# Two graph layers over 32 batches: another order of the TensorE groups within a batch

## What was changed

Within a batch, K3 and Q3 go ahead of V2 and V3; the X transposes go ahead of the G groups by one or two places, two of them standing before G0; and the next batch's K0 goes ahead of G3. The places where K is doubled over the partitions, where the last batch does its L groups and where it stores follow.

```diff
 ORDER = (
-    ("L", 0, -2), ("L", 1, -2), ("K", 2, 0), ("L", 2, -2), ("Q", 2, 0), ("L", 3, -2), ("V", 2, 0), ("V", 3, 0),
-    ("K", 3, 0), ("Q", 3, 0), ("G", 0, -1), ("X", 0, 1), ("G", 1, -1), ("X", 1, 1), ("G", 2, -1), ("X", 2, 1),
-    ("X", 3, 1), ("G", 3, -1), ("K", 0, 1), ("Q", 0, 1), ("V", 0, 1), ("V", 1, 1), ("K", 1, 1), ("Q", 1, 1),
+    ("L", 0, -2), ("L", 1, -2), ("K", 2, 0), ("L", 2, -2), ("Q", 2, 0), ("L", 3, -2), ("K", 3, 0), ("Q", 3, 0),
+    ("V", 2, 0), ("V", 3, 0), ("X", 0, 1), ("X", 1, 1), ("G", 0, -1), ("X", 2, 1), ("G", 1, -1), ("X", 3, 1),
+    ("G", 2, -1), ("K", 0, 1), ("G", 3, -1), ("Q", 0, 1), ("V", 0, 1), ("V", 1, 1), ("K", 1, 1), ("Q", 1, 1),
 )
...
-K_DOUBLE = {6: (2, 0), 15: (3, 0), 25: (0, 1), 31: (1, 1)}
+K_DOUBLE = {6: (2, 0), 13: (3, 0), 24: (0, 1), 31: (1, 1)}
 STORE = {2: 0, 4: 1, 7: 2, 9: 3}
-LAST_STORE = {25: 0, 30: 1}
+LAST_STORE = {26: 0, 31: 1}
...
-INSTEAD = {("K", 0, 1): ("L", 0, -1), ("V", 1, 1): ("L", 1, -1)}
+INSTEAD = {("Q", 0, 1): ("L", 0, -1), ("K", 1, 1): ("L", 1, -1)}
...
-AFTER_HAD = ((0, ("L", 1, -2)), (1, ("G", 0, -2)), (2, ("G", 3, -2)))
+AFTER_HAD = ((0, ("G", 3, -2)), (1, ("L", 1, -2)), (2, ("G", 1, -2)))
```

## The computation

```python
# layer 0: masked attention
h = jnp.maximum(_layernorm(x, axis=-1), 0.0)
q = (h @ Wq + bq).reshape(b, n, H, HD)
k = (h @ Wk + bk).reshape(b, n, H, HD)
v = (h @ Wv + bv).reshape(b, n, H, HD)
scores = jnp.einsum('bihd,bjhd->bhij', q, k) / jnp.sqrt(jnp.float32(HD))
mask = jnp.where(adj == 0, jnp.float32(-1000000000.0), jnp.float32(0.0))
weights = jax.nn.softmax(scores + mask[None, None, :, :], axis=-1)
x = x + jnp.einsum('bhij,bjhd->bihd', weights, v).reshape(b, n, H * HD)
# layer 1: graph convolution
h = jnp.maximum(_layernorm(x, axis=-1), 0.0)
deg = adj.sum(axis=1)
deg_inv_sqrt = jnp.where(deg > 0, jax.lax.rsqrt(deg), 0.0)
norm_adj = adj * deg_inv_sqrt[:, None] * deg_inv_sqrt[None, :]
x = x + jnp.einsum('nm,bmo->bno', norm_adj, jnp.einsum('bni,io->bno', h, weight)) + bias
```

## Baseline

| | before |
|---|---|
| time, median of 3 | 2943.9 us |
| profiled execution: its own time / span of its trace | 2944.98 / 2943.2 us |
| TensorE products busy | 2883.1 us (98%) |
| VectorE busy | 2547.2 us (87%) |
| ScalarE busy | 2224.7 us (76%) |
| GpSimd busy | 1913.7 us (65%) |
| chain that ended last, TensorE's share | 90% |

### One profiled run, no edit

One profiled execution on the slowest core, in us unless ns is written; L12 is line 12 of the kernel. 1 busy time (PEld: TensorE's weight loads), 2 busy tenths in 40 slices (PEclk: granted clock), 3 DMA queues, 4 the chain that ended last, 5 costly groups with the idle time before them and its releaser, 6 DMA issues.

```text
span 2943.2 us, 58954 instructions
## 1 busy us (share of the span) xinstructions
PE 2883.1 (98%) x16400; PEld 2501.9 (85%) x16400; DVE 2547.2 (87%) x5489; ACT 2224.7 (76%) x4116; POOL 1913.7 (65%) x1131
## 2 busy tenths in 40 slices
PE   6899999999999999999999999999999999999997
PEld 5788888888888888888888888888888888888886
DVE  6888888888888888888888888888888888888885
ACT  5777777877777777778777778777777777787773
POOL 2666666766666666666676667666666766666764
PEclk9999999999999999999999999999999999999999
DMA  5656655665656665656666556656566656566562
GB/s 155 161 143 153 159 147 145 160 157 144 163 142 154 153 163 143 155 147 157 154 151 157 146 145 163 157 143 162 145 150 153 164 146 153 146 156 158 145 151 72
DMA packets 374716, 442.68 MB, mean 150 GB/s; under 512 B 44176, under 2 KB 306320, under 8 KB 374672
## 3 DMA queue, kind: packets, MB, share of 16 engines
q1 hardware_dynamic: 374672, 442.15, 59.8%
HBM read 72.88 MB, written 33.55 MB: 36 GB/s over the span
## 4 chain that ended last, share of the span: by engine, by line
PE 90%; DVE 3%; DMA 2%; SPq 2%; issue 1%; ACT 1%; POOL 0%; DVEq 0%; ACTq 0%; POOLq 0%
PE group_bank L427 56%; PE score_bank L483 15%; PE o_bank L507 15%; PE o_bank L517 2%; PE group_bank L471 2%; SPq L370 1%; DMA KS<-KS 1%; DMA PTLO<-blocks 1%; DVE blocks L783 1%; DVE score_bank L773 1%; SPq L361 0%; DVE stats L826 0%; DVE KS L750 0%; POOL PTLO L1015 0%; DVE hT L758 0%
## 5 line engine op out<-in xcount | busy, mean ns | idle before, releaser
L1015 POOL TENSOR_TENSOR PTLO<-PTLO,PTHI 128x1024 fp32r<-128x1024 f32 x512 | 1231.1, 2404 | 739.3 <-ACT PTHI L618 738.5
L611 ACT ACTIVATE score_bank<-score_bank,nmin 128x512 f32<-128x512 f32 x1024 | 678.2, 662 | 414.6 <-DVE nmin L773 402.4
L773 DVE CUSTOM_DVE_ANT_0 score_bank<-score_bank,mask 128x512 f32<-128x512 f32 x1024 | 711.0, 695 | 242.1 <-PE score_bank L483 230.8
L783 DVE STREAM_TRANSPOSE blocks<-score_bank 128x512 f32<-128x512 f32 x1024 | 728.1, 711 | 64.3 <-ACT score_bank L611 58.3
L483 PE MATMUL score_bank<-KS,QS 128*128 128x512 f32 x2048 | 654.7, 401 | 25.5 <-DVE blocks L783 10.8
L507 PE MATMUL o_bank<-PTHI,VS 128*128 128x256 f32 x2048 | 540.2, 286 | 7.4 <-POOL PTLO L1015 7.1
L618 ACT CAST PTHI<-PTLO 128x1024 fp32r<-128x1024 f32 x512 | 536.7, 1048 | 14.0 <-DMA PTLO<-blocks 10.5
L507 PE MATMUL o_bank<-PTLO,VS 128*128 128x256 f32 x2048 | 531.3, 281 | 0.0
L507 PEld LDWEIGHTS o_bank<-PTHI,VS 128*128 128x128 f32 x2048 | 387.7, 189 | 43.5 <-issue 5.9
L507 PEld LDWEIGHTS o_bank<-PTLO,VS 128*128 128x128 f32 x2048 | 386.6, 189 | 31.7
L427 PE MATMUL group_bank<-AT,H 128*128 128x512 f32 x1524 | 401.1, 399 | 6.9 <-DVE H L953 6.6
(11 more groups left out here) (78 smaller groups left out, 3433.8 us busy)
## 6 DMA issues: line engine op xcount, KB each, us to landing
PTLO<-blocks SPq DMA_DIRECT2D x2048, 128.0 KB, 2.7
KS<-KS SPq DMA_DIRECT2D x256, 256.0 KB, 4.1
hn<-in_x_dram SPq DMA_DIRECT2D x128, 256.0 KB, 4.0
acc<-in_x_dram SPq DMA_DIRECT2D x128, 256.0 KB, 2.8
out_dram<-res SPq DMA_DIRECT2D x128, 256.0 KB, 2.6
blocks<-in_L_gnn_Wk_dram SPq DMA_DIRECT2D x1, 1024.0 KB, 6.8
res<-in_L_gnn_Wq_dram SPq DMA_DIRECT2D x1, 1024.0 KB, 9.4
acc<-in_adj_dram SPq DMA_DIRECT2D x1, 1024.0 KB, 11.6
```

Source lines behind the costliest of these rows:

```text
L611: nc.scalar.activation(scores[:], scores[:], ACT.Exp, scale=-1.0, bias=nmin[:, h, i:i + 1], accum_out=sums[:, h, i:i + 1]).then_inc(exp_do ...
L773: nc.vector.tensor_tensor_reduce(scores[:], scores[:], mask[:, i], 1.0, 3.4e38, ALU.add, ALU.min, nmin[:, h, i:i + 1]).then_inc(masked, 1)
L783: nc.vector.transpose(to[:, :, :, i % 2], score_bank[score_place(m)][:].rearrange("p (j c b) -> p b j c", j=TB, b=4)).then_inc(turned, 1)
L1015: nc.gpsimd.tensor_tensor(PTLO[:, k % 4], PTLO[:, k % 4].bitcast(F32), PTHI[:, k % 2].rearrange("p m q r -> p q m r").bitcast(F32), ALU.su ...
```

## Expected

TensorE was taken to bound the middle of the kernel without holes. The old 2943.9 us plus 1.5 us of new waits, with start and end as nothing, gave about 2945.5 us, range 2939 to 2953.

## Measured

Slower: a run takes 1.7% more time than it did.

The changed kernel took 2994.4 us (median of 4 runs, 2990.45 to 2997.73) against 2944.3 us, a ratio of 1.0169 with a 95% interval of 1.0152 to 1.0187: slower by 50 us. The profiled execution took 2997.73 us, its trace spans 2995.9 us.

The account below looks back on a forecast made before the run.

Parts of the forecast that it names:

- TensorE bounds the middle of the kernel without holes: Middle of the kernel: TensorE busy 909.62 of 910 us, so nothing to win there and only a new wait could show.
- the new wait: At the first adjacency group, which takes V3's bank: TensorE fills 1.81 us before it, V3's eviction costs 1.27 us if engines are free.
- 0.05 us of wait in each of some 30 batches: TensorE's wait for V3's bank in each batch, 1.5 us in all.
- the other banks have longer to come free: Group banks other than V3's: more time before their next user, so no wait was added for them.
- a wait of about 0.2 us: At V3's bank: VectorE's part of the eviction would end near 1430.9, against a need at about 1430.7.
- K3 and Q3, evicted earlier, would leave VectorE less behind: At V3's eviction: the reason for taking only 0.05 us of wait per batch.
- The rival: K3 and Q3's evictions on ScalarE delay TensorE: slower by 0.4 us per batch or more, from 2956 us; no chance given.
- Start and end: Loads, weight splits and closing chain, little touched by group order: plus or minus 2 us, taken as nothing.
- The prediction's way to a slower kernel: VectorE and ScalarE reach V3 another quarter microsecond late: TensorE waits 0.3 us in each of 30 batches, 2953 us.

## Review

### Why the prediction was wrong

The forecast was 2945.5 us, between 2939 and 2953 us: no gain, and a new wait of 0.05 us per batch. Measured were 2994.4 us.

1. That TensorE bounds the middle of the kernel without holes, and that nothing could be won there, held: it idled 0.4 us in 910 before, and no order tried was faster by more than its interval. The Trainium skill, "Perfetto Trace Analysis", section "Optimization Strategy", says of a gap that repeats on the engine that should be saturated that it can mean too little SBUF or PSUM for the next tile, and names buffer count and tile sizes. This trace has the same three banks and the same tiles in both kernels, and a gap of 1.05 us per batch in one: here the order of the groups made it.

2. The place of the new wait was right: G0, the first adjacency group, takes V3's bank and is asked for after two transposes of x (X0 and X1), a weighing and a pair of scores. The failed step is the size of the term, "0.05 us of wait in each of some 30 batches". It is 1.62 us per batch, 50 us in all, made of two waits: G0's on V3, 1.05 us of matmul wait, and X1's on V2, a weight load held for 0.39 us. Lengths of quarters bear this out: with G0's wait, from scores to the next weighing take 3.86 us (1455.17 to 1459.03) where the same quarter without a wait takes 2.56 (1461.58 to 1464.14), 1.30 more; the quarter with X1 takes 2.33 us where it takes 1.96 in the run with V2 and V3 put first, in which X1 waits for nothing, 0.37 more; together 1.67, against the 1.62 of a batch. The prediction also said that the other banks have longer to come free, and left out X1: V2's bank had about 5 us, but its eviction was over only 5.36 us after its last product (1448.79 to 1454.15), against 4.38 us before the change (1415.36 to 1419.74).

3. Why so large: the prediction timed V3's eviction by where ScalarE stood in the old order. There its PTHI cast began 0.92 us after the quarter's scores, and a copy behind the cast could begin 1.97 us after them. By its own working this left a wait of about 0.2 us, and it cut that to 0.05 us because K3 and Q3, evicted earlier, would leave VectorE less behind. The engine that was late is ScalarE: the cast began 2.04 us and V3's copy 3.11 us after the scores, and VectorE stood idle for 0.63 us until the copy was made.

   With V2 and V3 put first again and the rest of the change kept, the copy at that place (then Q3's) began 2.04 us after the scores, so it is the order of K, Q and V that sets ScalarE back. An estimate of why: by then ScalarE has evicted K3, Q3 and V2 instead of V2, V3 and K3, 0.8 us more work (1.39 us for Q3 against 0.58 for V3); the rest of the 1.1 us is not explained. The share of busy time does not show it: in the 11.7 us ahead of that copy ScalarE was busy for 11.18 us after the change and for 11.52 before.

   The Trainium skill, "PSUM — Partial Sum Buffer", section "Engine vs sequencer instructions", says that ScalarE and VectorE keep strictly to their order. The trace agrees: V3 was complete at 1453.46, and ScalarE made the osum copy and the PTHI cast before it came to V3 at 1455.40. With V3's copy alone put ahead of these two the kernel took 2972.3 us, 22 us less.

   The trace of the kernel before held the time that was to be forecast. At the same place in its batch stands Q3:

```profile
1427.58 0.62 PE L483 MATMUL score_bank<-KS,QS 128*128 128x512 f32 x2
...
1428.74 1.56 PE L427 MATMUL group_bank<-AT,H 128*128 128x512 f32 x6
...
1430.32 1.51 DVE L750 SCALAR_TENSOR_TENSOR QS<-group_bank,bq_cols,QS 64x512 fp32r<-64x512 f32 x2
```

   Q3 is complete at 1428.74, when G0 starts, and its bank is free at 1431.83, 3.09 us later. Less the 1.81 us that TensorE fills, this gives a wait of 1.28 us, as long as the one measured where G0 did take Q3's bank behind two transposes.

4. The main cause of the loss is two transposes side by side, groups of one part each, ahead of a group that takes a bank just filled: TensorE fills 1.81 us between V3's last product and G0, and V3's bank was free only 3.25 us after it. With X and G strictly in turn and everything else of the change kept, the kernel took 2960.7 us, 34 us less than the changed one. The rest, a wait on V2, which is evicted late when K3 and Q3 stand ahead of it, goes when V2 and V3 stand first as well: 2950.4 us. The last 5 us there are a wait of G1 on X0's eviction, 0.18 us per batch.

5. The rival, that K3 and Q3 ahead of V are costly by themselves, fell: that move alone, in the kernel before, took 2943.4 us, a ratio of 1.0002. V was evicted as late there, V3's bank free 3.25 us after its last product as in the changed kernel, and it cost nothing, since the next user of either bank came later. And with V2 and V3 first, but the two transposes still side by side, it took 2990.8 us, with G0 waiting 1.28 us per batch for Q3. So the order of K, Q and V decides only which eviction is met by the short distance.

6. Start and end were taken as nothing, within 2 us. Up to 243 us TensorE was busy 200.0 us after and 200.9 before, and 31 batches at 1.62 us make 50.2 us, where the medians differ by 50.1. The two profiled executions, from which the lengths of batches come, lie 52.8 us apart, so up to some 2.5 us may belong to start and end; the runs of the changed kernel alone spread over 7 us, so this is not resolved. The prediction's way to a slower kernel, ScalarE and VectorE reaching V3 later still, named the right mechanism at 0.3 us per batch, a fifth of what it was.

### What to carry to other kernels

When groups rotate through few PSUM banks, measure the distance to a bank's next user in TensorE time, not in groups, and set it against the time that a bank takes to come free in the trace at that place, from its last product to the end of its eviction, not against the two evicting instructions alone: a transpose of 0.44 us counts as a group in the rotation but hides almost none of an eviction that takes two engines 1.25 us and their queue besides. Keep short groups apart from each other, and where an order is changed, read the queue of the evicting engines in the new order, since moving two long evictions changes when each later one is reached. An eviction can also be put ahead in its engine's own order, which here gave back 22 us for the move of one copy.

### What the runs showed that I had not expected

How narrow the slack is on engines that are 75% and 85% busy over the whole kernel: in the stretch of 11.7 us ahead of V3's copy ScalarE was busy 96% of the time, and its copy of V2 began 3.3 us after V2 was complete. It was no wider before the change, 98% at the same place; only nobody asked for a bank so soon. Also, that G0's wait of 1.07 us in the batch shown made its quarter 1.30 us longer. Of the 0.23 us between them 0.16 are a matter of reading: the wait is counted from the recorded end of the scores, 1455.79, where without a wait the next matmul would have started at 1455.63. Where the rest goes, no run shows.
